# Scaling the cross attention's exponentials on ScalarE instead of VectorE, and two magnitude sums at another place

### What does this kernel compute?

```python
query = jnp.einsum('bnc,dc->bnd', teacher_features, Wq) + bq
key = jnp.einsum('bnc,dc->bnd', teacher_features, Wk) + bk
energy = jnp.einsum('bnd,bmd->bnm', query, key)
attention = jax.nn.softmax(energy, axis=-1)
x_m = jnp.einsum('bln,bmn->blm', teacher_logits, attention)
...
scale = 1.0 / jnp.clip(jnp.mean(jnp.abs(w)), 1e-05, None)      # ternary weights of the last MLP
```

### Which lines change?

VectorE keeps only the reciprocal of the row sums, and takes it at the end of step 0's list instead of in step 1. The four scalings go to ScalarE, as activations with the reciprocal as scale: tiles 0 and 1 at the end of step 0, tiles 2 and 3 in step 1 in place of the magnitude sums after `attention(1, 0)` and `attention(1, 1)`. Those two magnitude sums are made after `cross_in(3)`.

```diff
+                def e_norm(n):
+                    act.wait_ge(a["e_rec"], 1)
+                    act.activation(e[:, n], e[:, n], ACT.Copy, scale=erec[:, n:n + 1]).then_inc(a["norm"], 1)
...
                     if p + 1 < NP:
                         x_hi(i + NB)
-                    if p and b < NB - 1:
+                    if p == 1 and b < 2:
+                        e_norm(b + 2)
+                    elif p and b < NB - 1:
                         magnitudes()
...
                     if p == 1:
                         cross_in(3)
+                        magnitudes()
+                        magnitudes()
                     if queries:
                         attention(p, 3)
...
                     if queries and p:
                         magnitudes()
+                    if p == 0:
+                        e_norm(0)
+                        e_norm(1)
...
-                def cross_norm():
+                def cross_rec():
                     dve.wait_ge(a["e_exp"], NP)
                     dve.reciprocal(erec[:], esum[:]).then_inc(a["e_rec"], 1)
-                    dve.wait_ge(a["e_rec"], 1)
-                    for n in range(NP):
-                        dve.tensor_scalar(e[:, n], e[:, n], erec[:, n:n + 1], None, ALU.mult).then_inc(a["norm"], 1)
...
-                    if p == 1:
-                        cross_norm()
                     if p + 2 < NP:
                         stats_of(p + 2)
...
                     if more:
                         x_lo(NB * (p + 1) + 3)
+                    if p == 0:
+                        cross_rec()
```

### What did one profiled run look like?

The page is one execution under the profiler, slowest core; times in us unless marked ns, Lnnn a source line. Parts: engine busy times, 40 slices in busy tenths (PEclk is TensorE's granted clock), DMA queues, the critical chain, the costliest instruction groups (busy, mean ns, idle before and its releaser), DMA issues.

```text
span 702.4 us, 8093 instructions; the slowest of 8 cores (693.8 to 702.4 us)
## 1 busy us (share of the span) xinstructions
PE 595.9 (85%) x2586; PEld 439.6 (63%) x2586; DVE 505.4 (72%) x780; ACT 392.1 (56%) x705; POOL 385.8 (55%) x352
## 2 busy tenths in 40 slices
PE   0776988779959989989578998999999999999765
PEld 0565763327847868767456766868686767777432
DVE  3487568533799896765669696778888878876474
ACT  3564555385726543233577765676767585766324
POOL 2135554003775474312477998697878878666210
PEclk9997999678979999999689998999999999999969
DMA  8532272117956472400531323223232322216000
GB/s 248 171 105 60 82 212 82 35 72 228 295 188 206 166 211 82 159 0 1 109 124 32 93 68 88 67 68 102 68 101 69 102 52 57 62 33 247 0 1 30
DMA packets 33257, 73.35 MB, mean 104 GB/s; under 512 B 5648, under 2 KB 11024, under 8 KB 32576
## 3 DMA queue, kind: packets, MB, share of 16 engines
q1 hardware_dynamic: 33216, 72.84, 34.4%
HBM read 62.41 MB, written 4.92 MB: 96 GB/s over the span
## 4 chain that ended last, share of the span: by engine, by line
PE 33%; DVE 11%; issue 4%; POOL 2%; ACT 2%; DVEq 0%; ACTq 0%
PE pair_o L2127 7%; PE pair_o L2110 4%; PE pair_t L2161 3%; DVE scan_state L1974 2%; PE pair_g L108 2%; PE pair_g L109 2%; PE pair_g L110 2%; PE pair_s L108 2%; PE pair_s L110 2%; PE pair_s L2097 2%; PE pair_s L109 2%; PE pair_s L2098 2%; DVE X L1969 1%; DVE pair_nmax L1956 1%; DVE pair_qr_swapped L1934 1%
## 5 line engine op out<-in xcount | busy, mean ns | idle before, releaser
L1974 DVE TENSOR_TENSOR_SCAN scan_state<-scan_da,scan_state 128x512 f32<-128x512 f32 x64 | 101.3, 1583 | 5.9 <-POOL scan_state L1752 5.3
L1752 POOL TENSOR_TENSOR scan_state<-scan_u,scan_rows_b 128x512 f32<-128x512 f32 x64 | 99.1, 1549 | 1.7 <-DMA scan_rows_c<-bc_dram 1.7
L1766 POOL TENSOR_TENSOR scan_state<-scan_state,scan_rows_c 128x256 f32<-128x256 f32 x64 | 53.6, 837 | 49.4 <-DVE scan_state L1974 49.4
L1956 DVE TENSOR_REDUCE pair_nmax<-pair_s 128x1 f32<-128x512 f32 x64 | 43.7, 683 | 37.2 <-PE pair_s L2098 37.1
L114 POOL TENSOR_TENSOR ffn_wgu<-down_raw,ffn_wgu 128x1024 fp32r<-128x1024 f32 x14 | 37.8, 2700 | 57.9 <-ACT ffn_wgu L991 57.9
L2127 PE MATMUL pair_o<-pair_pt,pair_v 128*128 128x256 f32 x256 | 62.7, 389 | 6.5 <-DVE X L1969 6.5
L1768 POOL TENSOR_TENSOR scan_y<-scan_y,scan_state 128x256 f32<-128x256 f32 x64 | 58.1, 908 | 5.0
L2127 PEld LDWEIGHTS pair_o<-pair_pt,pair_v 128*128 128x128 f32 x256 | 49.0, 194 | 16.5 <-issue 9.1
L1884 ACT COPY pair_pt<-pair_t 128x512 f32<-128x512 f32 x64 | 37.4, 585 | 35.1 <-PE pair_t L2161 35.0
L2110 PE MATMUL pair_o<-pair_wo,pair_ot 128*128 128x512 f32 x112 | 52.6, 592 | 0.0
L1837 ACT ACTIVATE pair_probs<-pair_s,pair_nmax 128x512 f32<-128x512 f32 x64 | 44.0, 687 | 5.5 <-DVE pair_nmax L1956 5.2
(11 more groups left out here) (325 smaller groups left out, 1721.8 us busy)
## 6 DMA issues: line engine op xcount, KB each, us to landing
ternary_abs<-in_ffn_w SPq DMA_DIRECT2D x24, 352.0 KB, 4.5
ternary_raw<-in_ffn_w SPq DMA_DIRECT2D x24, 352.0 KB, 5.6
down_raw<-in_ffn_w SPq DMA_DIRECT2D x16, 512.0 KB, 6.0
base<-in_pair_w SPq DMA_DIRECT2D x8, 576.0 KB, 3.7
wq_dram<-ternary_quant SPq DMA_DIRECT2D x24, 176.0 KB, 4.2
base<-in_ffn_w SPq DMA_DIRECT2D x16, 256.0 KB, 4.3
scan_rows_b<-bc_dram SPq DMA_DIRECT2D x16, 256.0 KB, 3.9
pair_wo<-in_pair_w SPq DMA_DIRECT2D x8, 512.0 KB, 4.9
```

The lines of the kernel that those rows point to most:

```text
L1752: pool.tensor_tensor(st[:, m % 3], g.u[:, ct], rows_b[:, n % NROW], ALU.mult).then_inc(s["dbu"], 1)
L1766: pool.tensor_tensor(own, own, rows_c[:, n % NROW], ALU.mult).then_inc(s["z"], 1)
L1956: dve.tensor_reduce(nmax[:, q:q + 1], sc[q % 2][:], AX_X, ALU.max, negate=True).then_inc(s["nmax"], 1)
L1974: dve.tensor_tensor_scan(st[:, n % 3], da[:, n % 2], st[:, n % 3], 0.0, ALU.mult, ALU.add).then_inc(s["scan"], 1)
```

### How fast was the old version?

| | before |
|---|---|
| time, median of 2 runs | 705.02 us |
| the profiled execution's own time | 704.19 us |
| its span on the slowest core (core 4) | 702.4 us |
| spans of the 8 cores | 693.8 to 702.4 us |
| busy PE, DVE, ACT, POOL | 595.9, 505.4, 392.1, 385.8 us |
| mean granted TensorE clock, core 4 | 0.933 |

### What did the forecast say?

Bound by the hand-over of VectorE's scalings to TensorE, idle 9.15 us. Output projection start: 5.4 + 2.6 - 1.6 - 0.2 = 6.2 us earlier, 5.7 reaching the end: 699.3 us, range 696.3 to 703.0.

### Did it help?

New time over old: 0.994, so faster.

| | before | after |
|---|---|---|
| median of all runs on the same chips | 708.05 us (34 runs) | 705.79 us (35 runs) |
| ratio to before, 95% interval | | 0.994, 0.9913 to 0.9967 |
| the profiled execution's own time | 704.19 us | 698.98 us |
| its span on the slowest core | 702.4 us (core 4) | 697.2 us (core 0) |
| busy PE, DVE, ACT, POOL | 595.9, 505.4, 392.1, 385.8 us | 590.1, 503.7, 394.1, 386.0 us |

Both medians contain executions in which one die ran at a lower clock; the ratio leaves them out. 0.6% of 705.02 us is 4.2 us (2.3 to 6.1): faster, and well under 2%.

A forecast was written before the change was run, and what follows sets the result against it.

The forecast's parts named there:

- the scalings' place in VectorE's list as the cost: Tile step 1, before TensorE turns the exponentials: scalings queued behind other VectorE work; moving them lets TensorE turn 5.4 us earlier.
- the clock: TensorE after the exponentials' wait: idle near 3.2 us keeps the clock full, so 5.2 slow us become about 2.6.
- The two magnitude sums: ScalarE, step 1: they delay the last key and value copy, then the copy releasing the output projection, by 1.6 us.
- The normalising's slip: ScalarE, end of step 0: scaling tiles 0 and 1 first moves tile 2's normalising from 46.26 to about 46.8 us.
- ScalarE's queue: Before the output projection: ScalarE's queue becomes the limit, so TensorE's further gain is partly lost, 0.2 us.
- What reached the end: After the output projection's start: what follows waits for events, not a date, so 5.7 of 6.2 us reach the end.
- the way to 706.5 us: Later stages: loads keep their dates and absorb the gain, while ScalarE's 3 us of scalings and late sums delay copies.

### Why was the prediction right in sign and wrong in size?

**The main cause of the gain.** VectorE's four scalings stood behind the softmax, the weighted values and two remainders in its list, and TensorE waited 9.15 us for them. With the scalings made on ScalarE in the gaps of step 0 and early in step 1, it waits 2.93 us, and the exponentials are turned 6.2 us earlier. (All dates here count from TensorE's turn of tile 2's first normalised batch.) It is the place, not the engine: with the scalings left on VectorE and merely moved ahead of the softmax the turn of the exponentials came at 3.57 us instead of 11.67 and the kernel took 0.99 (0.9839 to 0.9961) of the time before; with ScalarE doing them at the old date the turn came at 10.55 us and the kernel took 0.9984 (0.9957 to 1.0011). This step of the prediction, the scalings' place in VectorE's list as the cost, was right; its 5.4 us were a little low.

**The total.** The forecast was 699.3 us, 5.7 us less. Measured was a ratio of 0.994, which is 4.2 us of 705.02, or 700.8 us. The median of all runs, 705.79 us, lies outside the forecast range of 696.3 to 703.0: the range stood on a median of two runs, 705.02 us, and over 34 runs the kernel before has 708.05. The ratio puts the time inside the range. The direction was right. The saving was put 1.5 us too high; the ratio's interval (2.3 to 6.1 us) would allow the 5.7, so it is the trace that shows which terms were wrong.

**The step that failed: the clock.** The prediction said that with a wait near 3.2 us TensorE's clock would stay full. The wait was 2.93 us, and the clock fell all the same on six of eight cores: on core 0 near 54.3 us, although TensorE worked again from 53.52. Between the turns of the exponentials' first and fourth bank the forecast gave 2.6 us to the clock; the median core got 0.7 (4.8 us instead of 5.5), and two cores, on which it stayed full, got 2.3. It varies by execution: behind the same 2.93 us wait the clock fell on two of eight cores when the changed kernel was run again, on five with only the next wait filled, and on all eight with the two sums moved to the end. With TensorE kept busy in this wait and the next by products that nobody reads, the stretch took 3.2 us on six cores and 3.5 on two, and the clock fell to half on none; that kernel took 0.9902 (0.9872 to 0.9933) of the time before.

**The second failure: a fall not foreseen.** The two magnitude sums were priced at 1.6 us of delay and at nothing for the clock. The wait before the output projection did grow, from 0.73 to 1.97 us, net 1.2 us. But the clock then fell inside the projection on six of eight cores (seven when the kernel was run again) and made it 5.40 us instead of 3.70. Loads landing at the time were the rival, and were refuted: with the wait filled the products took 3.70 us at a DMA share of 0.95. With the two sums moved behind the copy that releases the projection, it began 1.3 us sooner, took 3.70 us on all cores, and the kernel took 0.9874 (0.9832 to 0.9917) of the time before.

The Trainium skill's page "TensorE: Matmul & The Clock Gate", Part 1, says that the gate goes by how busy TensorE has recently been, on a schedule that doesn't start with the kernel. The trace agrees: the same program with the same 2.93 us wait was slowed on six of eight cores in one execution and on two of eight in another. That a wait is shorter than one behind which the clock was seen to fall is therefore no reason to expect the full clock.

**The normalising's slip.** The forecast had ScalarE's normalising of tile 2 slip by 0.5 us, for the two scalings ahead of it. It didn't: the time from VectorE's last remainder of step 0 to it is 1.96 us before (44.30 to 46.26) and 2.05 after (45.16 to 47.21). The scale factors it waits for come late in either kernel, as a 4-column instruction of VectorE (L135) took 1.23 us after and 1.32 before. The projection's start came 5.7 us earlier (6.2 for the first turn, 0.7 for the clock, less 1.2 for the sums) against a forecast of 6.2 (5.4 and 2.6, less 1.6 and 0.2 for ScalarE's queue). That these are so near is luck: the turn and the sums came out better than forecast, the clock 1.9 us worse. The projection's own 1.7 us then came on top.

**What reached the end.** The forecast let 5.7 of 6.2 us survive. Set beside each other, the saving at the projection's end and that of the whole kernel (ratio times 705.02 us) are: 4.2 and 4.2 us for the change, 5.5 and 4.6 when it was run again; 5.7 and 4.6 with the second wait filled, 7.2 and 6.9 with both; 6.6 and 7.1 with VectorE's scalings moved ahead of the softmax; 6.9 and 8.9 with the two sums last; 1.3 and 1.1 for ScalarE at the old date. Each first figure lies inside the interval of the second, but the intervals are 3.1 to 8.6 us wide and the first figure moves by 1.3 us between executions. So absorption by later loads, the way to 706.5 us, was not seen; how much of a microsecond saved in the first stage reaches the end stays open, and was not tested by itself.

### What carries over to other kernels?

When an engine waits for a short job, look first at what stands ahead of that job in its own engine's list: moving it may bring the gain with no other engine's help. When a long wait of TensorE is cut to a few microseconds, don't book the full clock as a gain, and ask whether work moved elsewhere opens a new wait just ahead of long products: the fall behind the first wait cost 1.6 us on most of the cores that it struck and 2.8 on two, the one in the projection 1.7. Work with no one waiting, like the magnitude sums, belongs behind the last copy that releases something.

### What did the runs show of the hardware that was not expected?

VectorE's scaling of 128x512 f32 took 0.92 us each at its old place (3.69 for four), beside GpSimd's sums and products, and 0.42 us each (1.68 for four) where GpSimd rested. Timeline of GpSimd in the kernel before, core 0, where the four scalings run from 55.32 for 3.69 us, and the lengths of the four (shortest, median and longest, ns):

```profile
55.42 1.50 POOL L498 TENSOR_TENSOR att_att<-att_pv 128x512 f32<-128x512 f32 x1
56.89 1.44 POOL L488 TENSOR_TENSOR att_prod<-att_q,att_kv 128x512 f32<-128x512 f32 x1
```

```profile
L617 DVE TENSOR_SCALAR rest<-rest,cross_erec x4: 474/984/1490, 55.3 to 58.5; 128x512 f32<-128x512 f32 x4
```

The first began before GpSimd's sum, and the last after GpSimd had ended (58.33): they took 0.49 and 0.47 us. The two between took 1.49 us each, beside GpSimd instructions of 1.50 and 1.44 us.

The 4-column L135 behaved alike on core 0 of the changed kernel: 1.23 us while GpSimd's products ran (43.28 for 3.79 us, to 47.07; L135 ended at 47.08), 0.59 us from 63.31, to 63.90 (GpSimd's products ran to 63.88), and 0.16 us at 28.67, where GpSimd rested. The Trainium skill's page "SBUF — State Buffer", section "SBUF: two separate sides", says that GpSimd and some instructions of VectorE share one pair of ports that one instruction holds alone to its end. The end of L135 with GpSimd's agrees with it; no run here changed GpSimd's work alone to test it. By this reading 2.0 us of the old 9.15 us wait (3.69 less 1.68) lay in the company of the scalings, not in their length. The reciprocal just ahead of them (0.16 us beside GpSimd) was not held at all.
